# Two merged VectorE steps and four biased Gelu operations in a second expert layer

### What is the reference?

```python
# attention of layer 1, per token: H = 16 heads, hd = 8
sK = softmax(K over the heads)
tran_V = einsum("bldh,blhe->blde", sK, V)
out = einsum("blhd,blde->blhe", softmax(Q over hd), tran_V)
# experts of layer 1: 8 experts, each token takes 2; D = 128, DF = 512
h = gelu(einsum("td,efd->tef", xf, W1) + b1)        # exact gelu
y = einsum("tef,edf->ted", h, W2) + b2
out = einsum("ted,te->td", y, w)
x = x + attention + out
```

### Which lines change?

In layer 1 the attention's two products and their two reductions, until now done tile by tile (1024 columns, four times), are each done in one operation of 4096 columns. The first bias of the expert is no longer put into PSUM by a product with a selection matrix; the first of the 12 products starts the accumulation, and ScalarE applies Gelu in four operations of 128 columns, each with its own bias column. For that ScalarE reads the block's expert number into a register. Layer 0 is as before.

```diff
--- before.py
+++ after.py
@@ -623,13 +623,20 @@
                     e.wait_ge(s_l1, 2 * pair - 2)
                 e.copy(xrT[:, pair % 2, :], px[:, 0:4 * D]).then_inc(s_xrout, 1)
 
-            def block_gelu(l, b):
+            def block_gelu(l, b, expert):
 
                 at = l * BLOCKS + b
+                en = expert(b) if l == 1 else None
                 e.wait_ge(s_l1, at + 1)
                 if at >= FR:
                     e.wait_ge(s_l2, at - FR + 1)
-                e.activation(hid_f[:, b % FR, :], ph[:, b % 2, :], ACT.Gelu).then_inc(s_gelu, 1)
+                if l == 1:
+                    for c in range(HC):
+                        ins = e.activation(hid_f[:, b % FR, c * P:(c + 1) * P], ph[:, b % 2, c * P:(c + 1) * P], ACT.Gelu,
+                                           bias=b1[:, col(en * HC + (NE * HC + c))])
+                else:
+                    ins = e.activation(hid_f[:, b % FR, :], ph[:, b % 2, :], ACT.Gelu)
+                ins.then_inc(s_gelu, 1)
 
             def block_out(l, b):
 
@@ -638,13 +645,13 @@
                 e.wait_ge(s_sent[b % RR], 16 * (at // RR))
                 e.copy(res[:, b % RR, :], po_of(l, b)).then_inc(s_res, 1)
 
-            def blocks_tick(l, tick):
+            def blocks_tick(l, tick, expert=None):
                 if l == 1 and (b := block_at(tick, DOWN + 1)) is not None:
                     block_out(l, b)
                 if (b := block_at(tick, 0)) is not None and b % 2 == 0:
                     block_in(l, b)
                 if (b := block_at(tick, 2)) is not None:
-                    block_gelu(l, b)
+                    block_gelu(l, b, expert)
 
             def scan_group(g, due):
 
@@ -716,7 +723,7 @@
 
             def head_group(g):
                 for i, tick in enumerate(ticks_of(1, g)):
-                    blocks_tick(1, tick)
+                    blocks_tick(1, tick, expert)
                     if g + 1 < GROUPS:
                         if i == QKV + 1:
                             v_out(g + 1)
@@ -724,12 +731,13 @@
                             head_exps(g + 1)
 
             e.wait_ge(s_topw, 2)
+            expert = experts_of(e)
             v_out(0)
             head_exps(0)
             for g in range(GROUPS):
                 head_group(g)
             for tick in range(BLOCKS, BLOCKS + DRAIN):
-                blocks_tick(1, tick)
+                blocks_tick(1, tick, expert)
             for g in range(GROUPS + 2):
                 if g < GROUPS:
                     weight(1, g)
@@ -831,15 +839,16 @@
                 if at >= 2:
                     e.wait_ge(s_gelu, at - 1)
                 xh, xl = (xrT[:, b // 2 % 2, (b % 2 * 2 + k) * D:(b % 2 * 2 + k + 1) * D] for k in range(2))
-                e.matmul(ph[:, b % 2, :].rearrange("p (c t) -> p c t", c=HC), b1_parts[:, :],
-                         chosen[:, bass.ds(en * HC + l * NE * HC, HC)].unsqueeze(2).to_broadcast([P, HC, P]),
-                         start=True, stop=False)
+                if l == 0:
+                    e.matmul(ph[:, b % 2, :].rearrange("p (c t) -> p c t", c=HC), b1_parts[:, :],
+                             chosen[:, bass.ds(en * HC + l * NE * HC, HC)].unsqueeze(2).to_broadcast([P, HC, P]),
+                             start=True, stop=False)
                 for c in range(HC):
                     w = bass.ds(en * HID + (l * NE * HID + c * P), P)
                     o = ph[:, b % 2, c * P:(c + 1) * P]
-                    e.matmul(o, w1h[:, w], xh, start=False, stop=False)
+                    e.matmul(o, w1h[:, w], xh, start=(l == 1), stop=False)
                     e.matmul(o, w1h[:, w], xl, start=False, stop=False)
-                    ins = e.matmul(o, w1l[:, w], xh, start=False, stop=(c == HC - 1))
+                    ins = e.matmul(o, w1l[:, w], xh, start=False, stop=(l == 1 or c == HC - 1))
                 ins.then_inc(s_l1, 1)
 
             def block_down(l, b, expert):
@@ -1350,15 +1359,13 @@
                 st.seq(e.tensor_reduce(ksum, k_.rearrange("p (c h) -> p c h", h=HEADS), AX_X, ALU.add))
                 e.reciprocal(qsum, qsum)
                 st.seq(e.reciprocal(ksum, ksum))
-                for t in range(TG):
-                    heads_last = product[:, 0, t, :].rearrange("p (d c h) -> p d c h", d=HD, c=HD)
-                    kt = k_[:, t * D:(t + 1) * D].rearrange("p (d h) -> p d h", d=HD).unsqueeze(2).to_broadcast(last)
-                    vt = v_of[g % 2][:, t * D:(t + 1) * D].rearrange("p (c h) -> p c h", c=HD).unsqueeze(1)\
-                        .to_broadcast(last)
-                    st.seq(e.tensor_tensor(heads_last, kt, vt, ALU.mult))
-                    st.done(e.tensor_reduce(raw[:, t * HD * HD:(t + 1) * HD * HD].rearrange("p (d c) -> p d c", c=HD),
-                                            heads_last, AX_X, ALU.add))
-                st.wait()
+                st.seq(e.tensor_tensor(product[:, 0, :, :].rearrange("p t c -> p (t c)"),
+                                       k_.rearrange("p (x h) -> p x h", h=HEADS).unsqueeze(2).to_broadcast(
+                                           [P, TG * HD, HD, HEADS]),
+                                       v_of[g % 2].rearrange("p (t c) -> p t c", c=D).unsqueeze(2).to_broadcast(
+                                           [P, TG, HD, D]), ALU.mult))
+                st.seq(e.tensor_reduce(raw, product[:, 0, :, :].rearrange("p t (x h) -> p (t x) h", h=HEADS),
+                                       AX_X, ALU.add))
                 e.tensor_tensor(t_[:, 0:TG * HD * HD].rearrange("p (t c d) -> p t d c", t=TG, d=HD),
                                 raw.rearrange("p (t d c) -> p t d c", t=TG, d=HD),
                                 ksum.rearrange("p (t d) -> p t d", t=TG).unsqueeze(3).to_broadcast(
@@ -1367,16 +1374,12 @@
 
             def head_out(g):
 
-                for t in range(TG):
-                    qt = q_of[g % 2][:, t * D:(t + 1) * D].rearrange("p (h d) -> p h d", d=HD).unsqueeze(2)\
-                        .to_broadcast(full)
-                    tt = t_[:, t * HD * HD:(t + 1) * HD * HD].rearrange("p (c d) -> p c d", d=HD)\
-                        .unsqueeze(1).to_broadcast(full)
-                    st.seq(e.tensor_tensor(product[:, 1, t, :].rearrange("p (h c d) -> p h c d", d=HD, c=HD),
-                                           qt, tt, ALU.mult))
-                    st.done(e.tensor_reduce(o_[:, t * D:(t + 1) * D],
-                                            product[:, 1, t, :].rearrange("p (c d) -> p c d", d=HD), AX_X, ALU.add))
-                st.wait()
+                st.seq(e.tensor_tensor(product[:, 1, :, :].rearrange("p t c -> p (t c)"),
+                                       q_of[g % 2].rearrange("p (x d) -> p x d", d=HD).unsqueeze(2).to_broadcast(
+                                           [P, TG * HEADS, HD, HD]),
+                                       t_[:, 0:TG * HD * HD].rearrange("p (t c) -> p t c", c=HD * HD).unsqueeze(2)
+                                       .to_broadcast([P, TG, HEADS, HD * HD]), ALU.mult))
+                st.seq(e.tensor_reduce(o_, product[:, 1, :, :].rearrange("p t (x d) -> p (t x) d", d=HD), AX_X, ALU.add))
                 o3 = o_.rearrange("p (c d) -> p c d", d=HD)
                 st.seq(e.tensor_tensor(o3, o3, qsum.unsqueeze(2).to_broadcast([P, TG * HEADS, HD]), ALU.mult))
                 e.tensor_tensor(x_all[:, group(g)], x_all[:, group(g)], o_, ALU.add).then_inc(s_att, 1)
```

### What does the profiler show before the change?

The page is one execution under the profiler, slowest core; times in us unless marked ns, Lnnn a source line. Parts: engine busy times, 40 slices in busy tenths (PEclk is TensorE's granted clock), DMA queues, the critical chain, the costliest instruction groups (busy, mean ns, idle before and its releaser), DMA issues.

```text
span 873.1 us, 15832 instructions
## 1 busy us (share of the span) xinstructions
PE 642.5 (74%) x4567; PEld 437.5 (50%) x4567; DVE 680.0 (78%) x1371; ACT 423.2 (48%) x734; POOL 559.7 (64%) x554
## 2 busy tenths in 40 slices
PE   0879136689999999999999706332898998998970
PEld 0324012236666565666666405332677777777650
DVE  4798799988776766767665488986999796998926
ACT  1587542338676556667552146300454534553434
POOL 2254157589898898889888704525667666776740
PEclk9875558889999999999999855556899999999995
DMA  6512342234444444443443260300111111111109
GB/s 171 195 58 72 122 84 73 95 110 134 123 120 120 119 118 119 119 120 114 118 120 102 61 193 1 96 1 3 41 42 39 41 37 40 39 44 36 46 21 285
DMA packets 69211, 78.40 MB, mean 90 GB/s; under 512 B 10896, under 2 KB 44150, under 8 KB 69136
## 3 DMA queue, kind: packets, MB, share of 16 engines
q1 hardware_dynamic: 55696, 57.46, 22.7%
q0 software_dynamic: 9216, 17.85, 7.3%
q10 hardware_dynamic: 4224, 2.10, 0.8%
HBM read 62.43 MB, written 15.99 MB: 90 GB/s over the span
## 4 chain that ended last, share of the span: by engine, by line
PE 41%; DVE 21%; POOL 15%; issue 11%; ACT 4%; DMA 2%; SPq 2%; another core or an unknown queue 2%; POOLq 0%; DVEq 0%; ACTq 0%
POOL work L501 7%; PE po L856 7%; PE pb L811 6%; PE pb L856 4%; DVE work L1215 4%; PE ph L840 4%; PE ph L834 3%; POOL results L487 3%; POOL xrow L481 3%; PE ph L842 3%; PE ph L841 3%; PE pb L945 2%; DVE big L1300 2%; POOL arena L290 2%
## 5 line engine op out<-in xcount | busy, mean ns | idle before, releaser
L487 POOL DMA_INDIRECT results<-res,pair_of x144 | 154.3, 1072 | 77.1 <-ACT res L639 39.5
L481 POOL DMA_INDIRECT xrow<-rows,row_of x144 | 153.4, 1065 | 41.5 <-issue 29.7
L1215 DVE TENSOR_TENSOR_SCAN work<-decay,pb 128x512 f32<-128x512 f32 x128 | 155.0, 1211 | 13.4 <-PE pb L811 10.9
L632 ACT ACTIVATE arena<-ph 128x512 f32<-128x512 f32 x144 | 86.6, 602 | 151.7 <-PE ph L842 113.7
L811 PE MATMUL pb<-work,idf 128*128 128x512 f32 x256 | 144.8, 654 | 13.5 <-POOL work L501 11.4
L856 PE MATMUL po<-w2f,arena 128*128 x864 | 125.2, 287 | 3.8 <-issue 3.7
L842 PE MATMUL ph<-xrT,w1l 128*128 128x128 f16 x576 | 115.4, 221 | 2.6 <-issue 2.5
L840 PE MATMUL ph<-xrT,w1h 128*128 128x128 f16 x576 | 116.2, 224 | 0.6 <-issue 0.4
L841 PE MATMUL ph<-xrT,w1h 128*128 128x128 f16 x576 | 114.9, 222 | 1.5 <-issue 1.5
L856 PEld LDWEIGHTS po<-w2f,arena 128*128 128x128 f32 x864 | 105.9, 192 | 7.9 <-issue 5.7
L616 ACT ACTIVATE decay<-big,avec 128x510 f32<-128x510 f32 x128 | 83.0, 710 | 47.8 <-DVE work L1215 47.6
(11 more groups left out here) (211 smaller groups left out, 1251.5 us busy)
## 6 DMA issues: line engine op xcount, KB each, us to landing
work<-c_rows SPq DMA_DIRECT2D x64, 256.0 KB
c_ring<-c_rows SPq DMA_DIRECT2D x64, 256.0 KB
decay<-in_w SPq DMA_DIRECT2D x16, 256.0 KB, 2.9
w2f<-in_w SPq DMA_DIRECT2D x8, 512.0 KB, 6.3
rows<-rows SPq DMA_DIRECT2D x16, 256.0 KB, 2.2
decay<-results SPq DMA_DIRECT2D x16, 256.0 KB, 4.2
big<-results SPq DMA_DIRECT2D x16, 256.0 KB, 4.6
xrow<-rows,row_of POOLq DMA_INDIRECT x144
```

Source lines behind the costliest of these rows:

```text
L481: e.indirect_dma_start(xrow[:, b % XR, :], None, rows_dram[l], bass.IndirectOffsetOnAxis(row_of[:, b:b + 1], 0)).then_inc(s_row[b % XR], 16)
L487: e.indirect_dma_start(res_dram[l], bass.IndirectOffsetOnAxis(pair_of[:, b:b + 1], 0), res[:, b % RR, :], None, bounds_check=NRES - 1, oob ...
L632: e.activation(hid_f[:, b % FR, :], ph[:, b % 2, :], ACT.Gelu).then_inc(s_gelu, 1)
L1215: e.tensor_tensor_scan(product_row(at), decay[:, n, :], pb[:, at % 3, :], 0.0, ALU.mult, ALU.add).then_inc(s_scan, 1)
```

### How long did it take before?

| | before |
|---|---|
| median of three runs | 876.15 us (873.70 to 876.53) |
| profiled execution, its own time | 875.44 us |
| its span | 873.1 us |
| TensorE matmul busy, share of span | 642.5 us, 74% |
| VectorE | 680.0 us, 78% |
| ScalarE | 423.2 us, 48% |
| GpSimd | 559.7 us, 64% |
| mean granted TensorE clock | 0.853 |

### What did the forecast say?

TensorE, barely ahead of VectorE, set the pace; after the change GpSimd would, at 25.7 us per group against about 27.5, 1.8 us for each of eight groups, 14 us in all: 862 us, range 850 to 877.

### Faster or slower?

Run time went up by 4.1%.

The changed kernel takes 913.10 us, median of ten runs (908.05 to 917.77), against 876.68 us for the kernel before beside it (ten runs, 873.70 to 879.93): a ratio of 1.0412, 95% interval 1.0384 to 1.0441, 36 us slower. The forecast was 862 us, 15 us faster.

What follows compares the result with a forecast made beforehand.

Steps and rivals of the forecast that it cites:

- GpSimd then sets the floor: 2.85 us per tick, 25.7 per group.: Second layer's expert stage: two indirect DMA issues per block, 1.128 and 1.123 us, each after 0.30 us, would set the pace.
- the 27.5 taken for the present pace: Second layer's expert stage: about 27.5 us per group of nine ticks now; 25.7 would save 1.8 us in each of eight.
- TensorE: 0.398 us per block removed, 28.7 us, on the path.: Second layer's expert blocks: dropping one selection product per block takes TensorE to about 24 us per group of nine ticks.
- ScalarE: four Gelus 1.1 us against 0.604, and it still fits.: Second layer's expert blocks: with the expert number's read, about 0.8 us more per tick, ScalarE going from 1.5 to 2.3 us.
- VectorE: 1.5 to 1.8 us less per group.: Second layer's attention: merging four operations into one, four times per group, saves start-up of about 0.15 us each; VectorE 24.5 us.
- The strongest way to the other side: Small Gelu, register read and issue at 0.6 us each make ScalarE's tick 3.3 us, kernel about 892 us; slower given 0.12.

### Why was the prediction wrong?

The main cause of the 36 us: the attention's merged VectorE operations change the rhythm of GpSimd's indirect DMA issues, and TensorE pays for it, with 53 us idle in the stage instead of 19 and a granted clock of 0.85 instead of 0.98. With the attention half alone the kernel was 2.7% slower, with the Gelu half alone 0.6%, together 3.3 of the 4.1%. With GpSimd relieved of the second layer's fetches (a plain DMA of other rows in their place, the gather left out) the attention half cost 0.3 us, 850.09 against 849.82 us for the kernel before relieved in the same way, and the whole change was 10.5 us faster than that, 839.35 us.

- **"GpSimd then sets the floor: 2.85 us per tick, 25.7 per group."** This is the step that failed. The prediction took the 1.12 us of an indirect issue (the GpSimd instruction that starts a fetch or a send) as fixed and so forecast a faster kernel. During a VectorE product of 4096 columns with both inputs in SBUF an issue did not end: it lasted 4.1 to 5.2 us, in nearly every group twice, against 1.0 alone and up to 2.0 under products of 1024 columns. The fetches went from 1123 to 1524 ns in the mean and GpSimd's busy time in the stage from 151 to 187 us. By these means GpSimd's own time, with 0.30 us before each issue, would be (1.524 + 1.232 + 0.60) x 9 = 30.2 us per group instead of 25.7, above the 27.5 taken for the present pace. The groups in fact took 34.2 to 34.6 us, so that this price is not all. The mean before already held such stretches; the question that was not asked is what a longer VectorE operation does to an instruction of another engine.
- **The second price was in no term.** Once let go, and likewise under the merged reductions, GpSimd issues six or seven indirect DMAs in a row, and 5 to 7 us into such a run TensorE gets one product per 0.7 us, or one per 1.4, for 2 to 5 us, then runs at half clock for some microseconds. Idle time of TensorE without a visible releaser rose from 13.4 to 37.1 us and its clock in the stage fell from 0.98 to 0.85. In the changed kernel with its products put back to 1024 columns and its reductions left merged no issue took more than 2.04 us, GpSimd was busy 158 us instead of 187, and the kernel still was 2.6% above before; the same kernel with a useless GpSimd memset of 0.68 us in every second tick was 0.4% above. That shows that the spacing of the issues matters, not only GpSimd's own time. In the attention half alone the same memset took the gaps inside the blocks from 37.8 to 9.7 us, but GpSimd then came late with the rows and no gain was shown (3.9% above before with it, 2.7 and in a single execution 4.3% without). In every trace with the fetches on GpSimd and without the memset nearly all of these gaps lie where five or more issues started in the 8 us before, also where no run reaches six (with the Gelu half alone 21.1 of 21.9 us); what TensorE lacks in those stretches the traces do not show, and it stays open.
- **"TensorE: 0.398 us per block removed, 28.7 us, on the path."** The path was right, the size was not. 0.398 us is the length of a pipelined product; in the trace before the next one starts 0.22 to 0.23 us behind it, so that 72 of them hold the engine for about 16 us. With GpSimd relieved as above, the Gelu half gave 10.7 us (850.09 to 839.35), and VectorE, at 24.4 us per group, was then the next limit. In the kernel itself the Gelu half alone was 0.6% slower: clock and gaps took the gain, and TensorE waited 15.3 us for Gelu where it had waited 0.7.
- **"ScalarE: four Gelus 1.1 us against 0.604, and it still fits."** The size was right, and that it fits held only in part: the four took 1.14 us from the first start to the last end, though a row gives 390 ns for one, and ScalarE was busy 141 of 261 us. Around the exponentials, where two table loads of 1.28 us already hold it up, the longer Gelus are late, and TensorE waited 14.8 us for ScalarE in the changed kernel, against 1.0 before and 2.4 with GpSimd relieved.
- **"VectorE: 1.5 to 1.8 us less per group."** Right in size: with GpSimd relieved the groups of the kernel before followed each other every 26.0 us and those of the whole change every 24.4. It bought nothing by itself (849.82 to 850.09 us): with the attention half alone TensorE was busy 194.65 of 202 us.
- **"The strongest way to the other side" was ScalarE's tick at 3.3 us, 892 us.** The side was right and the way was not: ScalarE was busy 141 of 261 us, and most of the loss ran through GpSimd.

In sum for the stage, as TensorE sees it: 226 us were 207 busy and 19 idle; 261 us are 208 busy, as the lower clock ate what was taken out, and 53 idle: 24 more without a visible releaser, 14 more behind ScalarE, and some 3 less of smaller kinds.

### What carries over to other kernels?

An engine that issues indirect DMAs is priced with what runs beside it: before merging VectorE operations with two SBUF inputs, look whether an issue in the trace is stretched when it falls into one, and lengthen that stretch to the new length. Look also at how closely the issues will then follow each other. Take the start-to-start distance, not the length of a row, for what a matmul costs. And when TensorE idles without a visible releaser in the middle of a block, line its gaps up with the other engines' issues and with the granted clock before counting on the time that a removed product leaves.

### What did the runs show of the hardware?

- An indirect DMA issue on GpSimd that meets a VectorE product of 4096 columns (float32, both inputs in SBUF) lasts until the product's end and about 0.9 us more, 5.15 us when both start together; under a reduction of 4096 columns it takes its usual 0.97 to 1.02 us.
- Six or seven indirect issues without a break, each 1.0 us with 0.3 us between, went with stretches in which TensorE started one instruction per 0.7 us, at a granted clock still of 1.00, which fell to 0.50 behind them. Six is not a threshold: with at most five in a row the gaps were 13.4 us in the stage of the kernel before and 23.4 us with the Gelu half alone. With at most three in a row and the fetches on SyncE's queue, at the same bytes, they came to at most 1.6 us.
- 27 us of useless work on GpSimd made the kernel with split products and merged reductions 19 us faster (ratio to before 1.0257 without it, 1.0041 with it). In the attention half alone no gain was shown.
